# Moving the weight folds out of the first attention's loop, loading the second unit's weights earlier, and regrouping the last part's matrix products

## The diff under test

- The raw Wo and Wv get places of their own: Wv over `cT` and `k_f`, Wo over `k_part`, each free once the keys have been transposed or the values projected. Wo is requested when the keys are transposed, not after the values.
- The second unit's four raw slots are loaded right after the values, no longer behind `fold_v`. ScalarE and GpSimd split their query halves at the end of the first stage.
- `fold_o` stands in steps 2 to 6 of the loop, not 4 to 11. `fold_v` stands behind the last output projection of the first attention, and writes to other PSUM banks. Its result is scaled by ScalarE in the second stage and split by GpSimd late in it.
- In the last part each of the four rounds of attention holds four early halves, and the high and low splits are placed to suit. The first two late gate products stand ahead of `boost_early`, without their low-rank terms, which are added afterwards.

```diff
...
-        wo, wv = by_block(W.raw[:, KB:KB + 2, :]), by_block(W.raw[:, KB + 2:KB + 4, :])
-        oa, vm_f = m.sb("oa", [P, KB, HPB, RANK]), m.sb("vm_f", [P, KB, HEADS1 * RANK])
-        cT = m.sb("cT", [P, KB, KEYS])
+        oa = m.sb("oa", [P, KB, HPB, RANK])
+        wv = m.sb("wv", [P, KB, D])
+        wv_flat = wv[:, :, :].rearrange("p k n -> p (k n)")
+        cT = wv_flat[:, 0:KB * KEYS].rearrange("p (k t) -> p k t", k=KB)
-        k_f, k_part = m.sb("k_f", [P, 2, D]), m.sb("k_part", [P, 2, HEADS1, 2, HD1], F32R)
+        k_f = wv_flat[:, KB * KEYS:KB * KEYS + 2 * D].rearrange("p (j d) -> p j d", j=2)
+        k_part = m.sb("k_part", [P, 2, HEADS1, 2, HD1], F32R)
+        wo = f32(k_part[:, :, :, :, :].rearrange("p j h a d -> p (j h a d)")).rearrange("p (k n) -> p k n", n=D)
...
-        vm_ps = [t[:, :].rearrange("p (i c) -> p i c", i=2) for t in (y_ps[1], o_ps[0])]
+        vm_ps = [t.rearrange("p (i c) -> p i c", i=2) for t in v_ps]
...
-        FOLD_O_AT = {4: (0,), 5: (1,), 6: (2,), 8: (3,), 9: (4,), 10: (5, 6), 11: (7,)}
-        FOLD_V_AT = {13: (0,), 14: (1,), 15: (2, 3), 16: (4,), 17: (5, 6), 18: (7,)}
+        FOLD_O_AT = {2: (0,), 3: (1, 2), 4: (3, 4), 5: (5, 6), 6: (7,)}
...
+            load(a4[:, :, :], A["a4"], a_in)
+            sp.wait_ge(kT_done[1], 2)
+            load(wo, A["wo4"], wo_in)
-            load(a4[:, :, :], A["a4"], a_in)
-            load(wo, A["wo4"], wo_in)
-            load(wv, A["wv4"], wv_in)
+            for s in range(KB, RAWS):
+                W.load(sp, s)
+            load(wv[:, :, :], A["wv4"], wv_in)
-                W.load(sp, s)
-            sp.wait_ge(vm_done, KB)
-            for s in range(KB, RAWS):
...
-            for i in range(KB - 1):
-                split_folded(KB + i, vm_w, vm_f, i)
+            pool.wait_ge(W.q_ready, KB)
+            for s in range(KB, KB + 2):
+                W.split_low(pool, nc.gpsimd, s, 0)
+            W.split_low_scaled(pool, KB + 2)
...
-                for n in FOLD_V_AT.get(s, ()):
-                    fold_v(n)
+            for n in range(2 * KB):
+                fold_v(n)
...
-            act.wait_ge(W.consts_ready, 2)
+                if s == STEPS - 1:
+                    act.wait_ge(W.consts_ready, 2)
+                    act.wait_ge(W.kv_hi_ready, 2)
+                    for half in range(2):
+                        W.split_high(act, 2, half)
+            for half in range(2):
+                W.split_high(act, 3, half)
+            W.split_high(act, KB, 0)
...
-            act.wait_ge(W.kv_hi_ready, 2)
-            for s in range(2, KB):
-                for half in range(2):
-                    W.split_high(act, s, half)
...
-            act.wait_ge(q_proj, TILES)
-            for s in range(KB, 2 * KB):
+            W.scale_raw(act, KB, 0)
+            W.split_high(act, KB + 1, 0)
+            W.scale_raw(act, KB + 1, 0)
+            for s in range(KB + 2, 2 * KB):
-            for s in range(KB, KB + 2):
-                W.scale_raw(act, s, 0)
...
-
-            def split_last_folded():
-                i = KB - 1
-                dve.wait_ge(f_scaled, 2 * KB)
-                own(nc.vector.tensor_copy(vm_w[0][:, i, :], vm_f[:, i, :]))
-                own.settle()
-                nc.vector.tensor_tensor(vm_w[1][:, i, :], vm_f[:, i, :], f32(vm_w[0][:, i, :]), ALU.subtract).then_inc(f_split, 1)
-
-            def scale_folded(i):
-
-                dve.wait_ge(vm_done, i // 2 * 2 + 2)
-                nc.vector.tensor_scalar(vm_f[:, i, :], vm_ps[i // 2][:, i % 2, :], W.ln[:, 0, i:i + 1], None, ALU.mult
-                                        ).then_inc(f_scaled, 1)
...
-                if s == 12:
+                if s == 9:
...
-            scale_folded(0)
-            scale_folded(1)
+            W.split_low(dve, nc.vector, 1, 1)
+            W.split_low(dve, nc.vector, 2, 0)
-            scale_folded(2)
-            scale_folded(3)
-            split_last_folded()
+            W.split_low(dve, nc.vector, 2, 1)
-            W.split_low(dve, nc.vector, 1, 1)
+            W.split_low(dve, nc.vector, 3, 0)
-            W.split_low(dve, nc.vector, 2, 0)
+            W.split_low(dve, nc.vector, 3, 1)
-            W.split_low(dve, nc.vector, 2, 1)
...
-        xn_ready, x1_ready, y_sum = left
+        xn_ready, x1_ready, y_sum, vm_done = left
+        vm_w, (vm_scaled, vm_high, vm_split) = folded[0], (m.sem(n) for n in ("vm_scaled", "vm_high", "vm_split"))
+        vm_f = M.xn[:, :, :].rearrange("p j (i c) -> p (j i) c", i=2)
...
+                    if d == 0:
+                        pe.wait_ge(vm_scaled, KB)
...
-                if W.prescaled(s, half) and (s, half) not in ((KB, 0), (KB + 1, 0)):
+                if s >= 2 * KB and W.prescaled(s, half):
-            for i in range(HALVES):
+            def scale_folded(i):
+                act.wait_ge(vm_done, i + 1)
+                nc.scalar.mul(vm_f[:, i, :], vm_ps[i // 2][:, i % 2, :], W.ln[:, 0, i:i + 1]).then_inc(vm_scaled, 1)
+
+            for i in range(4):
+            act.wait_ge(xT_done, KB)
+            for i in range(KB):
+                scale_folded(i)
+            for i in range(4, HALVES):
+                scale_x(i)
...
+                W.scale_raw(act, s, 1)
...
-            pool.wait_ge(W.q_ready, KB)
-            for s in range(KB, 2 * KB):
-                if W.prescaled(s, 0):
-                    W.split_low(pool, nc.gpsimd, s, 0)
-                else:
-                    W.split_low_scaled(pool, s)
+            W.split_low_scaled(pool, 2 * KB - 1)
...
+                if n == PAIRS + 1:
+                    pool.wait_ge(vm_scaled, KB)
+                    for i in range(KB):
+                        nc.gpsimd.tensor_copy(vm_w[0][:, i, :], vm_f[:, i, :]).then_inc(vm_high, 1)
+                    for i in range(KB):
+                        pool.wait_ge(vm_high, i + 1)
+                        nc.gpsimd.tensor_tensor(vm_w[1][:, i, :], vm_f[:, i, :], f32(vm_w[0][:, i, :]), ALU.subtract
+                                                ).then_inc(vm_split, 1)
...
-            for half in range(2):
-                weights_low(3, half)
...
-            pool.wait_ge(nmax_ready, 1)
...
+                    pe.wait_ge(vm_split, KB)
...
-                                                start=(k == 0 and n == 0), stop=(k == KB - 1 and n == 2 and not boost))
+                                                start=(clear and k == 0 and n == 0), stop=(k == KB - 1 and n == 2 and not boost))
...
-            def late(p):
+            def late_gate(p):
-                    dst = gate_ps[q % 2][:, i * SEQ:(i + 1) * SEQ]
-                    gemm(dst, 0, 2 * p + i, boost=True)
-                    last = boost(dst, 2 * p + i, False)
+                    gemm(gate_ps[q % 2][:, i * SEQ:(i + 1) * SEQ], 0, 2 * p + i, boost=True, clear=(i == 0))
...
+            def boost_late(p):
+                for i in range(2):
+                    last = boost(gate_ps[p % 2][:, i * SEQ:(i + 1) * SEQ], 2 * p + i, False, stop=(i == 1))
...
+            def late_up(p):
+                q = p - EPAIRS
...
+            early(2, 3)
-            early(2, 3)
+            early(4, 5)
-            early(4, 5)
+            early(6, 7)
-            early(6, 7)
+            early(8, 9)
-            early(8)
+            early(10, 11)
-            early(9)
+            early(12, 13)
-            early(10, 11)
+            early(14, 15)
-            early(12, 13, 14, 15)
+            late_gate(EPAIRS)
+            late_gate(EPAIRS + 1)
-            for p in range(EPAIRS, NPAIRS):
-                late(p)
+            boost_late(EPAIRS)
+            boost_late(EPAIRS + 1)
+            late_up(EPAIRS)
+            late_up(EPAIRS + 1)
+            for p in range(EPAIRS + 2, NPAIRS):
+                late_gate(p)
+                boost_late(p)
+                late_up(p)
...
+            keep(0)
-            keep(0)
+            keep(1)
-            keep(1)
+            keep(2)
-            keep(2)
+            keep(3)
-            keep(3)
+            keep(4)
-            copy_p(3, 0)
-            keep(4)
-            copy_p(3, 1)
+            copy_p(3, 0)
+            weights_high(GU_UNIT + 2, (2,))
+            keep(6)
+            copy_p(3, 1)
+            weights_high(GU_UNIT + 2, (3,))
+            keep(7)
+            weights_high(GU_UNIT + 3, (0,))
-            weights_high(GU_UNIT + 2, (2, 3))
-            keep(6)
-            keep(7)
-            weights_high(GU_UNIT + 3, (0, 1))
+            weights_high(GU_UNIT + 3, (1,))
...
-            weights_low(GU_UNIT, (2,))
-            keep_low(4)
+            weights_low(GU_UNIT, (2, 3))
-            keep_low(5)
-            weights_low(GU_UNIT, (3,))
-            keep_low(6)
+            for s in range(4, FILLS):
+                keep_low(s)
-            weights_low(GU_UNIT + 1, (0,))
+            weights_low(GU_UNIT + 1, (0, 1))
-            weights_low(GU_UNIT + 1, (1,))
-            weights_low(GU_UNIT + 1, (2,))
```

(49 more changed lines are left out.)

## The computation

```python
x = layernorm(x + attn(x, cond))        # 16 heads of 32; q, k, v and the probabilities are rounded to integer grids
x = layernorm(x + xattn(x, ctx))        # self and cross attention, 8 groups of 2 heads of 128, inputs rounded to fp8
x = layernorm(x + ffn(x))

def ffn(residual):                      # 256 tokens, D = 512, F = 2048, rank R = 16, 16 heads of 32
    x = rmsnorm(residual, ln1_w)
    attn = causal_attention(x @ Wq.T, x @ Wk.T, x @ Wv.T) @ Wo.T
    mod = 0.1 * tanh(attn @ A)                                  # 256 x 16
    h = rmsnorm(residual, ln2_w)
    gate = silu(h @ W_in_base.T + mod * (h @ A) @ B)
    up = h @ W_up_base.T
    return residual + (gate * up) @ W_down.T
```

## Baseline

| | |
|---|---|
| time, median of 3 runs | 443.77 us (442.42 to 444.18) |
| the profiled execution's own time | 444.47 us |
| its span on the slowest core (core 7) | 442.7 us |
| spans of the 8 cores | 434.8 to 442.7 us |
| TensorE matmul (PE) busy | 385.8 us (87%) |
| VectorE (DVE) busy | 326.9 us (74%) |
| ScalarE (ACT) busy | 265.7 us (60%) |
| GpSimd (POOL) busy | 158.5 us (36%) |
| the chain that ended last | PE 49%, DVE 17%, issue 10%, ACT 8%, POOL 7%, DMA 5% |
| bytes moved | 50.52 MB, mean 114 GB/s |

### One profiled run, no edit

One profiled execution on the slowest core, in us unless ns is written; L12 is line 12 of the kernel. 1 busy time (PEld: TensorE's weight loads), 2 busy tenths in 40 slices (PEclk: granted clock), 3 DMA queues, 4 the chain that ended last, 5 costly groups with the idle time before them and its releaser, 6 DMA issues.

```text
span 442.7 us, 6852 instructions; the slowest of 8 cores (434.8 to 442.7 us)
## 1 busy us (share of the span) xinstructions
PE 385.8 (87%) x2217; PEld 315.1 (71%) x2217; DVE 326.9 (74%) x824; ACT 265.7 (60%) x619; POOL 158.5 (36%) x191
## 2 busy tenths in 40 slices
PE   3996699962866999999999999889998898999993
PEld 1484587842755878877777777667797787899882
DVE  0687568597878999978778879889857676674752
ACT  1326977387374866877758676876524675685700
POOL 1440010325684335545454423443325000016851
PEclk9987555565776888999999999999999999999999
DMA  6962302066144334253332325236560032082001
GB/s 180 313 197 74 121 1 95 4 201 225 50 146 151 128 98 143 65 174 97 95 100 94 117 74 187 101 95 200 181 179 17 33 118 74 4 286 96 1 1 47
DMA packets 22099, 50.52 MB, mean 114 GB/s; under 512 B 3664, under 2 KB 5248, under 8 KB 22016
## 3 DMA queue, kind: packets, MB, share of 16 engines
q1 hardware_dynamic: 22064, 50.08, 35.4%
HBM read 49.50 MB, written 0.52 MB: 113 GB/s over the span
## 4 chain that ended last, share of the span: by engine, by line
PE 49%; DVE 17%; issue 10%; ACT 8%; POOL 7%; DMA 5%; SPq 2%; POOLq 0%; ACTq 0%; DVEq 0%
PE at_pq_ps L1124 5%; PE at_pkv_ps L1151 4%; PE ff_f_ps L1949 4%; PE at_o_ps L1225 4%; PE ff_s_ps L1949 3%; PE ff_pT_ps L1949 3%; PE at_s_ps L1197 3%; PE ff_m_ps L2009 2%; PE ff_f_ps L2009 2%; DVE at_xq L123 2%; DMA sh_raw<-in_wo 2%; PE s_pT_ps L481 2%; DMA sh_raw<-in_w_self 2%; PE at_pT_ps L1214 2%; PE s_s_ps L559 2%
## 5 line engine op out<-in xcount | busy, mean ns | idle before, releaser
L274 POOL TENSOR_TENSOR sh_w_kv<-sh_raw,sh_w_kv 128x512 fp32r<-128x512 f32 (+1 forms) x48 | 64.2, 1354 | 20.5 <-ACT sh_w_kv L252 20.3
L1124 PE MATMUL at_pq_ps<-sh_w_q,at_xq 128*128 128x512 f32 x128 | 37.7, 444 | 9.0 <-DVE at_xq L123 8.5
L1324 ACT ACTIVATE at_e<-at_s_ps,at_nmax 128x256 f32<-128x256 f32 x64 | 29.7, 484 | 12.4 <-DVE at_nmax L1557 12.4
L1124 PEld LDWEIGHTS at_pq_ps<-sh_w_q,at_xq 128*128 128x128 f32 x128 | 26.4, 216 | 14.6 <-DVE at_xq L123 8.9
L1197 PEld LDWEIGHTS at_s_ps<-at_k_f,at_q_f 128*128 128x128 f32 x128 | 25.1, 198 | 11.3 <-issue 8.5
L1197 PE MATMUL at_s_ps<-at_k_f,at_q_f 128*128 128x256 f32 x128 | 31.9, 394 | 1.3 <-ACT at_e L1324 1.3
L1225 PE MATMUL at_o_ps<-at_pT,at_v_f 128*128 128x512 f32 x64 | 30.9, 606 | 0.0
L1146 PE MATMUL at_pkv_ps<-sh_w_kv,at_xq 128*128 128x256 f32 x128 | 20.7, 326 | 9.9 <-DVE at_kn L1548 9.9
L274 DVE TENSOR_TENSOR sh_w_q<-sh_raw,sh_w_q 128x512 fp32r<-128x512 f32 x24 | 26.4, 1118 | 2.7 <-ACT sh_w_q L252 2.7
L1146 PEld LDWEIGHTS at_pkv_ps<-sh_w_kv,at_xq 128*128 128x128 f32 x128 | 19.6, 236 | 12.1 <-DVE at_kn L1548 11.8
L1831 POOL TENSOR_TENSOR ff_att<-sh_xn,ff_att 128x512 fp32r<-128x512 f32 x4 | 5.5, 1376 | 59.7 <-ACT ff_att L2115 59.7
(11 more groups left out here) (308 smaller groups left out, 1081.5 us busy)
## 6 DMA issues: line engine op xcount, KB each, us to landing
sh_raw<-in_w_self SPq DMA_DIRECT2D x16, 512.0 KB, 7.0
sh_raw<-in_w_cross SPq DMA_DIRECT2D x16, 512.0 KB, 3.5
sh_raw<-in_wproj SPq DMA_DIRECT2D x16, 512.0 KB, 3.8
sh_raw<-in_w_gu SPq DMA_DIRECT2D x16, 512.0 KB, 4.2
sh_raw<-in_w_down SPq DMA_DIRECT2D x8, 512.0 KB, 5.5
sh_raw<-in_wqk SPq DMA_DIRECT2D x4, 512.0 KB, 3.8
sh_raw<-in_wkv SPq DMA_DIRECT2D x4, 256.0 KB, 6.9
sh_raw<-in_wq SPq DMA_DIRECT2D x4, 256.0 KB, 6.6
```

Source lines behind the costliest of these rows:

```text
L274: if scale is not None else ops.tensor_tensor(lo, src, f32(hi), ALU.subtract))
L1124: last = nc.tensor.matmul(pq_ps[j][:, :], xq8[:, 3 * kind, k, j * P:(j + 1) * P], w[:, d % 2, k, :], start=(k == 0 and y == 0), stop=(k == ...
L1324: last = nc.scalar.activation(e[u][:, i, :], s_ps[:, i, :], ACT.Exp, bias=nmax[u][:, i:i + 1], accum_out=den[u][:, i:i + 1])
```

## A guess before measuring

The prediction took two DMA waits and the folds to bound the first stage: 3 + 5 - 4 + 3 - 2 = 5 us there, plus 3 us in the last part, made 8 us less, 435.8 us, between 429.5 and 442.

## Timing with the edit

Run time went down by 3.2%.

The changed kernel takes 429.11 us (428.84 to 429.32), against 443.38 us for the kernel before in the same comparison: a ratio of 0.9679, with a 95% interval of 0.9656 to 0.9701. That leaves out when the first loads landed. Differences are taken before rounding. Disturbed runs are left out everywhere; of the experiment with all splits put back, two runs remain, so it has no ratio.

What follows compares the result with a forecast made beforehand.

Steps and rivals of the forecast that it cites:

- the 4 us charged for `fold_v`: Behind the first attention's last projection: the part of the returning folds not fitting TensorE's 3.72 us idle, about 4 us paid again.
- the wait for Wo: First stage, at the first `fold_o`: requesting Wo some 7 us earlier gains 3 us of the chain's 8.75 us.
- the opening of the second attention: Start of second stage: second unit's weights there early, ScalarE free when the transposes are done, 3 us gained.
- The folds: First attention's loop: `fold_v`, about 7.8 us, leaves; VectorE and ScalarE then limit the steps, so 5 us gained.
- The last part: Four rounds of the last part: TensorE idled 5 us in three stretches; even rounds fill about 3 us.
- the price of 2 us: Against the opening's gain: GpSimd splits three query blocks ahead of the deviations, ScalarE gets four more scalings; 2 us back.
- The rival: Path into second stage and last rounds: half-clock `fold_v`, GpSimd's splits, waits for `keep` copies; 447 us, chance of slower 0.07.

## Looking back

### Why the prediction had the direction right and the size wrong

The prediction said 435.8 us, 8 us less; the kernel measured 429.11 us, 14.3 us less than before. The direction was right and the sum was too small. The step that failed most is the 4 us charged for `fold_v` (Wv by the folded Wo) behind the first attention's last projection: there it cost nothing. Two other terms, the wait for Wo and the opening of the second attention, were sized from the wrong rows.

**The main cause.** Up to the second attention's first query product the kernel gained 9.6 us of the 14.3, and moving the two folds gave most of it. Before, TensorE was full in the first loop at the half clock: in one stretch of 6 us after the other 5.78 to 6.00 us of matmuls at a granted clock of 0.50 (1.2 GHz). With only the loads changed, the stretch from the last value product to the first query product took 68.1 us (68.2 before); with loads and both folds as changed, but the weight splits as before, 60.8 us. So the two folds, together with the scaling and splitting of their result, which moved along, are worth 7.3 us. With `fold_o` (Wo by A) alone back in its old steps the kernel took 432.4 us, and the stretch was 2.3 us longer than the changed kernel's 58.7 us; the other 5 us go to `fold_v` by difference, which was not run alone.

**The wait for Wo, forecast at 3 us: nothing.** The prediction read 8.75 us of DMA in the chain that ended last as time in which TensorE stood still, and counted a third of it because ScalarE was nearly full. But the 8.75 us run from the request to the landing, and TensorE worked on steps of the loop for most of them. On the core of that chain it idled 2.80 us for Wo, and on four of the eight cores not at all (timeline of the kernel before, core 7):

```profile
47.29 1.00 PE L529 MATMUL s_q_ps<-s_a,sh_raw 128*128 128x16 f32 x4 [2.80 <-DMA sh_raw<-in_wo]
```

With the loads alone changed, Wo was there early and the kernel took 443.0 us, a ratio of 0.9977 (0.9956 to 0.9998). ScalarE was then busy for 6.00 of the 6 us behind that point on core 2, which fits its setting the pace of the steps. The early Wo may still be what lets `fold_o` stand in steps 2 to 6, where TensorE has room: on core 2 `fold_o` now starts at 38.1 us, and Wo used to land at 43.2 us. No run put that load alone back.

**The folds, forecast at 5 us for leaving the loop and 4 us paid again behind it: this step failed most.** The 5 us came, by the difference above; the 4 us did not. The prediction priced the returning folds at their half-clock 7.8 us less the 3.72 us in which TensorE idled. They took 3.68 us, at a clock of 1.00, and ended 2.90 us before the transposes, which wait for VectorE's normalised rows. With GpSimd's query splits back in their old place, the stretch from the last projection to the transposes took 4.1 us with the folds in it, against 4.5 us before without them. So nothing was paid again. The earlier place of `fold_o` (2.3 us measured) was not in the sum at all.

**The opening of the second attention, forecast at 3 us gained and 2 us given back: 4.9 us gained and 2.8 us given back, and not by the reason given.** The prediction read the chain, which had the weights' DMA and ScalarE's splits there (on that core ScalarE idled 1.6 us for those weights). With the weights early and the splits in their old places, the opening, from the first transposes to the first query product, stayed at 9.8 us. What made it 4.9 us is that splits of weights into high and low parts left it. Before, GpSimd split query weights while VectorE rounded the first inputs, and a widening of 512 columns (fp16 to fp32) took 1.45 us on six of the eight cores; afterwards it took 0.49 us. With GpSimd's splits alone put back, the opening was 8.3 us, the widening took 0.89 us and the instruction ahead of it 1.31 us instead of 0.29. With VectorE's two low parts and ScalarE's high parts put back too, it was 9.8 us. The trace has the two low parts in front of the rounding there, 2.64 us of VectorE's time, so the rest is put down to them; no run moved them alone. The same GpSimd work now stands ahead of the row deviations, and there it costs 2.5 us (6.6 us from the last projection to the transposes, against 4.1 us). So the price of 2 us was about right; the gain was sized from the wrong engine. By time alone, the place of GpSimd's splits is a wash: 430.01 against 429.11 us, with ratios whose intervals overlap. The Trainium skill's page "GPSIMD Engine Reference", section "Key points", says that GpSimd shares its SBUF interfaces with VectorE; the trace agrees as far as the durations of the widening go.

These terms make up the first part: of the 5 us forecast for it the 3 us for Wo fall away, the 4 us are not paid, `fold_o` adds 2.3 us and the splits 1.1 us more than forecast, 9.4 us together against 9.6 us measured.

**The last part, forecast at 3 us: 4.0 us.** With the last part as before, the kernel took 433.51 us, and that part took 120.8 us against 116.8. The prediction had the even rounds (four early halves of the gate and up products in each of the four rounds of attention) fill idle time, and they did: from the first transposes to the last weighing TensorE idled 5.9 us before and 2.9 us after (median of the eight cores), and the rounds took in four more early halves for 2.2 us more (69.8 us to the last weighing against 67.6). But those halves had covered the wait for the modulation, which the prediction did not price. The two gate products ahead of the low-rank terms cover it now: with them back behind, TensorE idled 4.83 us for the modulation, the last part was 3.4 us longer than before the change (124.2 us), and the kernel took 435.76 us.

**The rival did not come true.** The strongest way to the other side, 447 us, had `fold_v` at half clock and GpSimd's splits both on the path into the second stage, and the denser rounds waiting for ScalarE's copies of the finished halves. GpSimd's splits were on the path (2.5 us); `fold_v` ran at the full clock and was not; and the last part kept its 4.0 us.

### What to carry to other kernels

A DMA in the chain that ended last is an upper bound: its 8.75 us ran from request to landing, the engine behind it idled 2.80 us, and taking the wait away alone gave nothing. Work that leaves a stretch in which one engine is full is worth at most its duration at that stretch's clock (here some 5 of `fold_v`'s 7.8 us), and it may cost half where it goes: price each place by its own rows. Before work goes to an idle engine, see which engine works beside it: beside GpSimd's splits a widening on VectorE took up to three times as long (1.45 us against 0.48).

### What was unexpected of the hardware

A short VectorE instruction can be held up for nearly as long as a GpSimd instruction beside it runs. In the changed kernel GpSimd no longer waits for the first softmax maxima before it splits B, and a VectorE instruction of 8 columns falls into it (timeline, core 2):

```profile
317.43 4.61 POOL L1830 TENSOR_TENSOR ff_b_w<-ff_kept,ff_b_w 16x2048 fp32r<-16x2048 f32 x1
317.71 4.36 DVE L2216 TENSOR_SCALAR ff_nmax<-ff_mx 128x8 f32<-128x8 f32 x1
```

In the kernel before, on the same core number, the same instruction came ahead of GpSimd's:

```profile
325.66 0.17 DVE L2195 TENSOR_SCALAR ff_nmax<-ff_mx 128x8 f32<-128x8 f32 x1
```

It took 4.36 us instead of 0.17 us, and ended 0.03 us after GpSimd's. On all eight cores it took 3.1 to 4.4 us. With the whole last part as before, where GpSimd waits for the maxima again, it took 0.17 us. It may be part of why the changed kernel's first stretch of rounds was emptier (8.26 us of matmuls in 11 us); no run put that wait alone back, so its cost is open.

An idle TensorE cost more than its wait: after 4.83 us of standing idle in the last part, the granted clock was 0.56 on the mean over the next 5 us, so mostly the lower of its two levels (1.2 GHz), and 8 products took 2.08 us instead of 1.12. The Trainium skill's page "TensorE: Matmul & The Clock Gate", Part 1, says that the default state is throttled and that activity releases the throttle; that trace agrees, with a clock of 1.00 in the 5 us that follow. The first attention's loop before the change does not: on core 2 TensorE was busy for 5.78 to 6.00 of every 6 us from 62 to 86 us, and the granted clock stayed at 0.50.
